# The tail of a conditioned attention kernel: turning the last four z2 ahead of a waiting projection, and interleaving the steps of the last four slots

**Trace summary.** One profiled execution on the slowest core, in us unless ns is written; L12 is line 12 of the kernel. 1 busy time (PEld: TensorE's weight loads), 2 busy tenths in 40 slices (PEclk: granted clock), 3 DMA queues, 4 the chain that ended last, 5 costly groups with the idle time before them and its releaser, 6 DMA issues.

```text
span 594.8 us, 12221 instructions
## 1 busy us (share of the span) xinstructions
PE 557.2 (94%) x4579; PEld 440.6 (74%) x4579; DVE 473.8 (80%) x1048; ACT 347.3 (58%) x1301; POOL 153.4 (26%) x147
## 2 busy tenths in 40 slices
PE   2998989899999999999999999999999999997647
PEld 2676766678878778878887788878878778785546
DVE  5676788788888888888888888888888877888645
ACT  2716575666656656567655656567665655777212
POOL 1031100113233332223223332213323322211225
PEclk9999999999999999999999999999999999999889
DMA  7740421010111111121112111121111111111112
GB/s 241 269 155 19 151 77 41 19 36 19 54 55 53 40 52 55 54 72 36 54 56 59 42 43 55 54 72 37 37 36 54 37 38 35 37 37 35 37 54 88
DMA packets 19867, 37.13 MB, mean 62 GB/s; under 512 B 2049, under 2 KB 2113, under 8 KB 19809
## 3 DMA queue, kind: packets, MB, share of 16 engines
q1 hardware_dynamic: 19696, 36.31, 18.3%
q10 hardware_dynamic: 112, 0.03, 0.0%
HBM read 27.95 MB, written 8.39 MB: 61 GB/s over the span
## 4 chain that ended last, share of the span: by engine, by line
PE 92%; DVE 3%; ACT 2%; DMA 1%; issue 1%; POOL 0%; ACTq 0%
PE bank_b L245 31%; PE bank_a L245 29%; PE bank_t L311 10%; PE score L303 6%; PE bank_y L322 5%; PE bank_t L282 3%; PE bank_y L329 2%; PE bank_y L282 2%; DMA yT<-in_mask_BxS_ff_dram 1%; ACT probs L506 1%; PE bank_a L382 1%; PE bank_t L245 0%; DVE neg_max L702 0%; ACT k_T L493 0%; PE bank_y L245 0%
## 5 line engine op out<-in xcount | busy, mean ns | idle before, releaser
L506 ACT ACTIVATE probs<-score,neg_max 128x128 f32<-128x128 f32 x512 | 180.0, 377 | 8.5 <-DVE neg_max L702 8.5
L506 ACT ACTIVATION_READ_ACCUMULATOR probs<-score,neg_max 128x1 f32 x512 | 111.6, 218 | 0.0
L702 DVE TENSOR_REDUCE neg_max<-score 128x4 f32<-128x512 f32 x128 | 88.5, 692 | 4.4
L600 POOL TENSOR_TENSOR rstd<-var,minus_half 128x1 f32<-128x1 f32 (+1 forms) x37 | 24.7, 667 | 260.2 <-DVE var L675 207.1
L699 DVE TENSOR_TENSOR score<-score,mask_row 128x512 f32<-128x512 f32 x128 | 88.5, 691 | 2.0 <-PE score L303 2.0
L311 PE MATMUL bank_t<-ident,probs 128*128 128x128 f32 x512 | 79.1, 277 | 8.7 <-ACT probs L506 6.6
L311 PEld LDWEIGHTS bank_t<-ident,probs 128*128 128x128 f32 x512 | 60.1, 140 | 28.4 <-DVE probsT L707 10.4
L605 POOL TENSOR_TENSOR v<-v,mask_tab 128x512 f32<-128x512 f32 x32 | 42.1, 1315 | 124.5 <-DVE v L691 124.5
L707 DVE COPY probsT<-bank_t 128x512 f32<-128x512 f32 x64 | 44.2, 690 | 28.7 <-PE bank_t L311 28.7
L524 ACT ACTIVATE hT_hi<-late 128x512 fp32r<-128x512 f32 x30 | 19.0, 632 | 76.2 <-DVE late L746 76.2
L512 ACT ACTIVATE probsT<-bank_t 128x512 f32<-128x512 f32 x64 | 37.9, 593 | 35.6 <-PE bank_t L311 35.6
(11 more groups left out here) (151 smaller groups left out, 1152.0 us busy)
## 6 DMA issues: line engine op xcount, KB each, us to landing
z<-in_x_dram SPq DMA_DIRECT2D x32, 256.0 KB, 2.7
res<-in_x_dram SPq DMA_DIRECT2D x32, 256.0 KB, 2.9
out_dram<-res SPq DMA_DIRECT2D x32, 256.0 KB, 2.0
late<-in_L_cond_emb_w_dram SPq DMA_DIRECT2D x2, 2048.0 KB, 8.0
mask_row<-in_mask_BxS_ff_dram SPq DMA_DIRECT2D x8, 256.0 KB, 3.7
y<-in_L_cond_q_w_dram SPq DMA_DIRECT2D x4, 256.0 KB, 7.7
v<-in_L_cond_k_w_dram SPq DMA_DIRECT2D x4, 256.0 KB, 7.0
late<-in_L_cond_v_w_dram SPq DMA_DIRECT2D x4, 256.0 KB, 7.3
```

The lines of the kernel that those rows point to most:

```text
L506: last = act_fn(probs[h][:, cols], score[h][:, cols], ACT.Exp, bias=neg_max[:, s % 2, c:c + 1], accum_out=exp_sum[:, s % 2, c:c + 1])
L702: V.tensor_reduce(neg_max[:, s % 2, h * GB:(h + 1) * GB], score[h][:, :].rearrange("p (b n) -> p b n", b=GB), axis=AX_X, op=ALU.max, negat ...
```

**Starting point.**

- device time, median of 3: 598.06 us (596.65 to 598.11)
- the profiled execution's own time: 596.57 us
- its span: 594.8 us
- busy TensorE / VectorE / ScalarE / GpSimd: 557.2 / 473.8 / 347.3 / 153.4 us

**Task.**

```python
def layer_norm(x, w, b):
    m = jnp.mean(x, axis=-1, keepdims=True)
    v = jnp.var(x, axis=-1, keepdims=True)
    return (x - m) / jnp.sqrt(v + LN_EPS) * w + b
xn = layer_norm(x, norm_w, norm_b)
q = (xn @ q_w + q_b).reshape(Bx, Tx, H, -1)
k = (xn @ k_w + k_b).reshape(Bx, Tx, H, -1)
att = jnp.einsum('bnhl,bmhl->bnmh', q, k)
att = att + (1.0 - mask) * -1000000.0
att = jax.nn.softmax(att, axis=2)
v = ((xn @ v_w + v_b) * src_mask[:, :, None]).reshape(Bx, Tx, H, -1)
y = jnp.einsum('bnmh,bmhl->bnhl', att, v).reshape(Bx, Tx, Dx)
e = jax.nn.silu(emb) @ emb_w + emb_b
scale, shift = jnp.split(e[:, None, :], 2, axis=2)
h = layer_norm(y, sb_norm_w, sb_norm_b) * (1.0 + scale) + shift
h = jax.nn.silu(h) @ out_w + out_b
return x + h
```

**Modification.** After the last slot TensorE turns the z2 of sequences 28 to 31 before the projection of 27, in place of after it. VectorE's and ScalarE's tail steps, which went sequence by sequence, are interleaved: the next sequence's modulate stands before the SiLU of the one before, and its tanh before the copy. `add_out` of 27 moves from behind the SiLU of 28 to ahead of the SiLU of 31. Two waits on `h_split` are added on ScalarE, before the tanh of 30 and of 31, whose buffers were those of 26 and 27. GpSimd's and SyncE's programs are as before.

```diff
-            project_out(SEQS - 5, bank_b)
             for n in range(SEQS - GB, SEQS):
                 turn_z2(n, h_banks[n % GB])
+            project_out(SEQS - 5, bank_b)
             for n in range(SEQS - GB, SEQS):
                 if o_banks[n % GB] is bank_a:
                     pe.wait_ge(out_added, SEQS - 5)
...
             keep_h(SEQS - 5)
-            for n in range(SEQS - GB, SEQS):
-                tanh(n)
-                keep_h(n)
+            tanh(SEQS - 4)
+            tanh(SEQS - 3)
+            keep_h(SEQS - 4)
+            sc.wait_ge(h_split, SEQS - 5)
+            tanh(SEQS - 2)
+            keep_h(SEQS - 3)
+            sc.wait_ge(h_split, SEQS - 4)
+            tanh(SEQS - 1)
+            keep_h(SEQS - 2)
+            keep_h(SEQS - 1)
...
             for n in range(SEQS - GB + 1, SEQS):
                 normalise_y(n)
             silu(SEQS - 5)
-            for n in range(SEQS - GB, SEQS):
-                modulate(n, h_banks[n % GB])
-                silu(n)
-                if n == SEQS - GB:
-                    add_out(SEQS - 5, bank_b)
+            modulate(SEQS - 4, h_banks[0])
+            modulate(SEQS - 3, h_banks[1])
+            silu(SEQS - 4)
+            modulate(SEQS - 2, h_banks[2])
+            silu(SEQS - 3)
+            modulate(SEQS - 1, h_banks[3])
+            silu(SEQS - 2)
+            add_out(SEQS - 5, bank_b)
+            silu(SEQS - 1)
             for n in range(SEQS - GB, SEQS):
                 add_out(n, o_banks[n % GB])
```

**After the run.**

| | before | after |
|---|---|---|
| device time, median of 4 | 597.36 us (595.62 to 598.11) | 590.55 us (590.35 to 591.76) |
| the profiled execution's own time | 596.57 us | 590.55 us |
| its span | 594.8 us | 588.7 us |

A forecast was written before the change was run, and what follows sets the result against it. The prediction took the last 26 us as bound by a relay between engines. Gains of 5.4 + 1.8 us, less 0.5 to 1.5, made 6 us off 598.06: 592.2 us, range 590.4 to 594.2.

The forecast's parts named there:

- Main cause: After projection 27: the relay of sequence 28 moves beside projection 27, ready at 572.3, ahead of 573.31; 5.4 us earlier.
- The interleaving: VectorE's and ScalarE's tail: two modulates, 2.76 us, counted in the relay from 566.9; no gain of its own named.
- Start of projection 28: TensorE, last sequences: projection 28 starts where projection 27 ends, at 573.31, 5.4 us earlier.
- the clock's gain: TensorE, projection 28: without a pause ahead it takes about 2.8 us instead of 4.59, another 1.8 us gained.
- What is given back: GpSimd: two bias additions (2.97 us) delay split 29 to near 576.6, so projection 29 waits 0.5 us; loss 0.5 to 1.5.
- The rival that didn't come: TensorE, from 573.3: short pauses keep four projections at the lower level, up to 5.6 us each, about 602 us; held unlikely.

**Why the prediction was right, and where single steps missed.**

The prediction gave 592.2 us, range 590.4 to 594.2, about 6 us less than before. Measured were 590.55 against 597.36 us, ratio 0.9888 (0.9869 to 0.9908), and in the traces the last matmul ends 6.06 us earlier.

**Main cause, foreseen.** Before, the four z2 of the last group were turned only behind the output projection of sequence 27, so the whole relay of sequence 28 (modulate, tanh, SiLU, copy, split) passed between the end of projection 27 and the start of projection 28: 5.38 us, in which TensorE turned for 1.75 us and stood idle for 3.63. With the turns ahead of projection 27 that stretch is 0.26 us. With the turns moved and nothing else changed the kernel took 593.17 us beside 597.79 of the kernel before (ratio 0.9936, interval 0.9918 to 0.9954), and the tail, from the start of the SiLU of sequence 27 to that of the last addition of the output, got 4.03 us shorter (one trace each), of the 6.08 of the whole change. With the interleaving and no early turns it took 598.89 us, 0.1 to 0.4% slower.

**The interleaving, not priced apart.** The prediction added both up and named no share for it. It is worth 2.05 us of tail once the turns are early, since without it VectorE sits in the add of 27 until projection 27 has ended, TensorE then stands idle for 2.62 us ahead of sequence 29, and in projection 29 the clock falls to its low level, so that it takes 4.61 us where the change takes 3.08. That slower projection is 1.53 of the 2.05 us. Without the early turns it costs 0.90 us. The two halves of the change are not additive: the later one pays only when the first has made the z2 available.

**Start of projection 28: right in kind, its size missed.** The prediction let it start where projection 27 ended, at 573.31, 5.4 us earlier, with 27 as slow as before (4.39 us). It started at 572.22, 6.5 us earlier, since projection 27 took 3.00 us. The turns in what was a pause of 5.55 us left TensorE two shorter ones (1.58 and 1.95 us), and the granted clock was 1.00 from 568 to 572 us, where it had been 0.57; that the turns are the reason is likely, not shown (see the rival below). The prediction had given the clock's gain only to projection 28, where it did come (4.59 to 3.05 us, 1.5 of the predicted 1.8).

**That extra microsecond bought nothing.** With six more matmuls in projection 27, which made projection 28 start 0.92 us later, the tail was 19.22 us against 19.21: GpSimd, not TensorE, sets the start of projection 29. By an estimate from the rows the faster projection 28 bought nothing by itself either: 4.59 us, as before, from 572.22 would end at 576.81, and projection 29 started at 576.78. With both as slow as before (4.39 and 4.59 us from 568.96) projection 29 would start at 577.94, 1.2 us later; so about 4.9 of the 6.06 us don't hang on the clock. No run shows that case.

**What is given back: named in the right place, its size a little under.** The prediction had projection 29 wait for GpSimd, with two bias additions between the splits of 28 and 29, and put the split's end near 576.6. It ended at 576.73: the split of 28 ended 0.2 us earlier than reckoned, and that of 29 took 1.68 us in place of 1.27. The pause was 1.51 us and not 0.5, because projection 28 was done earlier. The last three projections took 8.70 us against 8.26. Together 1.95 us, against 0.5 to 1.5 in the sum. The too small gain at projection 27 and the too small loss at projection 29 are one and the same miss and cancel, so the sum came out at 6 and the measured one at 6.06. The terms of the sum left room for 5.7 to 6.7; that the middle was met so closely is luck.

**What bounds the tail now.** GpSimd's in-order list. With the two additions put behind the split of 29 the pause only moved from projection 29 to projection 30, and the tail got only 0.39 us shorter. With a single addition ahead of the last two splits it got 1.58 us shorter in the trace; the kernel took 589.48 us beside 596.06 of the kernel before, ratio 0.9888 (0.9858 to 0.9918), no better than the change's own, so the timed runs don't confirm that gain. In the traces what counts is GpSimd's work up to the split of 30, not which split it delays.

**The rival that didn't come.** The prediction's strongest way to a slower kernel was that the short pauses would hold TensorE at the low level for all four projections. The granted clock was 1.00 in every window from 562 to 584 us. The prediction held it unlikely because the clock was seen to rise within a projection. The page's slices of 14.9 us are too coarse for that, but the timeline of the kernel before has it: the matmuls of projection 27 took 0.63 us each up to 571.22 and 0.40 or less from 572.00.

**Is the gain the clock after all?** Not in the main. With dummy turns in the old pause and the relay's order kept, the kernel took 595.95 us beside 597.79 (ratio 0.9969, interval 0.9952 to 0.9987), 1.8 us less, or 0.8 to 2.9 by the interval, where the turns moved for good brought 4.6. In its traced execution both projections were still slow (4.58 and 4.35 us) and the tail 0.31 us longer. So early turns don't ensure the high clock for projection 27. The five traced kernels in which it was high had all met the low stretch shortly before, from 558 to 562 us (0.57 or 0.58); the one with the dummy turns had not (1.00). So the time at which the low stretch falls may matter as much as the turns; how often each comes is left open.

**What to carry to other kernels.**

In an in-order engine's program, look for small producers (here four turns, 2 us) that stand behind a long consumer of another item though their input is ready: moving them ahead lets the other engines' whole relay run beside the wait. Interleave the downstream engines only together with that; alone it lengthened the first relay. After such a move ask which engine's list, added up to the last item it releases, now sets each start (GpSimd here), since a faster or slower step elsewhere, like projection 27, then changes nothing, or buys less than its own length.

**What the runs showed of the hardware.**

The low clock stretch does not always fall on the same code. From 558 to 562 us, in code that all kernels share, the granted clock was 0.57 before and 1.00 in the execution with the dummy turns. The Trainium skill, page "TensorE: Matmul & The Clock Gate", section "What's actually happening", says that the hardware which watches TensorE's activity and gates its clock runs freely and doesn't restart with the kernel, so that the point of the change varies; the traces agree, with the 0.57 and 1.00 just told. A projection of 12 matmuls that meets the low stretch takes 4.35 to 4.61 us in place of 2.7 to 3.1. The kernel with only the turns moved fell to it about 1 us after a pause of 2.62 us, while the change kept 1.00 through pauses of 1.58, 1.95 and 1.51 us. The kernel with the dummy turns fell to it about 1 us after pauses of 2.02 and 1.94 us, so the length of the last pause alone doesn't decide it.

VectorE's SiLU, which reads two operands from SBUF, is stretched while GpSimd works, and modulate, which reads its tile from PSUM, isn't. Timeline of the kernel after:

```profile
569.37 0.68 DVE L753 SCALAR_TENSOR_TENSOR v<-v 128x512 f32<-128x512 f32 x1
...
570.79 1.29 POOL L624 TENSOR_TENSOR zT_lo<-v,zT_hi 128x512 fp32r<-128x512 f32 x1 [1.89 <-ACT zT_hi L524]
...
571.25 1.39 DVE L753 SCALAR_TENSOR_TENSOR v<-v 128x512 f32<-128x512 f32 x1
...
572.04 3.01 POOL L620 TENSOR_TENSOR res<-res,o_bias 128x512 f32<-128x512 f32 x2
...
572.55 1.36 DVE L747 TENSOR_SCALAR late<-score,mod_tab 128x128 f32<-128x128 f32 x4
...
573.83 1.76 DVE L753 SCALAR_TENSOR_TENSOR late<-late 128x512 f32<-128x512 f32 x1
...
575.00 1.72 POOL L624 TENSOR_TENSOR zT_lo<-v,zT_hi 128x512 fp32r<-128x512 f32 x1
```

With GpSimd idle the SiLU took 0.68 us; begun during a split or a bias addition it took 1.39 and 1.76 us, while the modulate beside the additions stayed at 1.36. The split of 29 in turn took 1.72 us against 1.29 for that of 28. The Trainium skill, page "SBUF — State Buffer", section "Who interferes with whom", says that a VectorE instruction with two SBUF inputs contends with a GpSimd instruction that reads SBUF, that the order of issue decides which of the two is blocked, and that a VectorE instruction with at most one SBUF input doesn't contend outside the two-port modes. The trace agrees: the SiLU at 571.25 came after the split of 28 and was stretched, while the split kept its 1.29 us; the split of 29 came after the SiLU at 573.83 and was itself stretched; the modulate was not. The SiLUs of 29 to 31 took 4.30 us together after the change and 3.16 before it (1.39, 1.76 and 1.15 against 1.21, 0.96 and 0.99). How much of this reached the kernel's time wasn't measured apart.
